# A third PSUM bank for the gathered message pairs of a graph layer

## The chip, the cores and the metric

The kernel runs on one core of one Trainium2 chip. The metric is the device time of one execution in microseconds; lower is better. Engines are called PE (TensorE; PEld is its weight load), DVE (VectorE), ACT (ScalarE), POOL (GpSimd) and SP (SyncE).

## The reference

```python
x = x + gnn(layernorm(x), W, src, dst, edge_weight)   # x is 12500 x 256
x = x + ffn(layernorm(x)[None], ...)[0]               # top-1 of 8 experts, 256 -> 1024 -> 256

def gnn(x, W, edge_row, edge_col, edge_val):          # 200000 edges, sorted by edge_col
    support = x @ W
    msgs = support[edge_col] * edge_val[:, None]
    return segment_sum(msgs, edge_row, num_segments=12500)
```

The change touches the gather `support[edge_col]`.

## The kernel before

The work runs in stages. The edges, sorted by the node that they read, are cut into 112 chunks. A front part finds for every edge its bucket of 128 target nodes and its place; beside that, `support` is computed and stored to HBM as two float32r parts of each row. Then comes the **message stage**, the one of the change; after it the sum over buckets (`sum_buckets`, line 1651 on PE), the routing, and the expert layers.

In the message stage each chunk has 16 columns of 128 message slots, `CW` = 16, so 8 pairs of columns. Loops run over 28 iterations of four chunks (`turns`, `CITER` = 28, `CU` = 4), the first and the last of them unrolled outside the loop. For chunk s the engines do this:

- SP (`windows`, line 520) loads the 128 support rows that the chunk's edges can point to into `win[:, k]`, one of four slots, k being s modulo 4. It waits until the gather of chunk s - 4 in that slot is done (`g_m`), so that a load is issued three chunks ahead of its use.
- PE (`permute`, line 1597) sorts the chunk's edge fields into slots by 14 small matmuls into bank 0. It waits for DVE's `select` of that chunk.
- DVE (`fields`, lines 1012 to 1020) reads bank 0 and writes the fields into `dstc`, `put` and the tail of the message rows `msg`. `msg` has four chunk slots, and `fields` first waits until the rows sent from this slot four chunks ago have left (`g_sent[k]`).
- PE (`spread`, line 1608) broadcasts `dstc` into banks 1 to 4 by 16 matmuls. DVE (`place_messages`, line 1037) turns each of the four banks into one quarter of the one-hot tile `oht` (`g_oht`).
- PE (`gather`, line 1619) multiplies one-hot columns with the window: per pair of columns four matmuls of 128x256 into one bank, the two float32r parts summed there. `gather(s, k, q)` does pairs 2q and 2q + 1 and raises `g_m` by one for each pair.
- ACT (`evict`, line 1374) copies each finished pair, 128x512 float32, from PSUM to `msg` and raises `g_msg`.
- POOL (`send_rows`, line 683) sends four message planes a chunk, each of two pairs, by an indirect DMA of 128 rows of 4128 bytes to `bounce` in HBM, once both pairs have been evicted; rows without a place are left out by the bounds check. After the last chunk it waits for all sends, and then starts to fetch for the sum (line 701).

The order on PE is written out by hand in `messages`:

```python
permute(s + 1, (k + 1) % 2)
pe.wait_ge(g_win[k], it * 16 + 16)
gather(s, k, 0)
gather(s, k, 1)
gather(s, k, 2)
spread(s + 1, (k + 1) % CU)
gather(s, k, 3)
```

On DVE one turn is: the four `oht` quarters of chunk s, `fields(s + 1)`, `select(s + 2)` (lines 994 to 1004). The pairs alternate between banks 5 and 6, so a pair may start only when the pair two before it has been evicted; the wait is

```python
since(pe, g_msg, s * (CW // 2) + pair - 1)
```

Bank 7 is used in other stages, by `HB` of the expert layers and by the placing of rows (line 1574), and lies idle in the message stage.

Of the kernel before, what the change touches and what calls it, by code (L numbers as in the profile page):

```python
# [5 lines left out]
def bass_gnn_then_top1_ffn(  # L6
# [23 lines left out]
    ACT = mybir.ActivationFunctionType  # L30
# [3 lines left out]
    N, D = x.shape  # L34
# [33 lines left out]
    CW = PL * K4  # L68
# [42 lines left out]
    with ctx:  # L111
# [3 lines left out]
        def sem(name):  # L115
            return ctx.enter_context(nc.semaphore(name))
# [54 lines left out]
        def sb_in(stack, name, shape, dt=f32):  # L171
            return stack.enter_context(nc.sbuf_tensor(name, shape, dt))
# [76 lines left out]
        oht = sb_in(chunk, "oht", [P, 2, CW, P], f32r)  # L249
# [4 lines left out]
        def oh2(slot):  # L254

            return msg[:, 2 * BPL + slot // 2, slot % 2 * K4 * P:(slot % 2 + 1) * K4 * P].rearrange("p (k m) -> p k m", k=K4)
# [26 lines left out]
        ps = ctx.enter_context(nc.psum_tensor("ps", [P, 8, 512], f32))  # L283
# [59 lines left out]
        g_msg = sem("g_msg")  # L343
# [64 lines left out]
        def since(eng, semaphore, count):  # L408

            if isinstance(count, int) and count <= 0:  # L410
                return
            eng.wait_ge(semaphore, count)
# [20 lines left out]
        def turns(eng, n, body):  # L433

            body(0)
            with eng.Fori(1, n - 1) as it:
                body(it)
            body(n - 1)
# [852 lines left out]
        def _(act):  # L1291
# [76 lines left out]
            with act.If(is_local > 0):  # L1368
                def evict(it):
                    for k in range(CU):  # L1370
                        s = it * CU + k
                        for pair in range(CW // 2):
                            act.wait_ge(g_m, s * (CW // 2) + pair + 1)
                            nc.scalar.activation(msg[:, k * PL + pair // 2, pair % 2 * 2 * D:(pair % 2 + 1) * 2 * D],  # L1374
                                                 ps[:, 5 + pair % 2, :], ACT.Copy).then_inc(g_msg, 1)
                turns(act, CITER, evict)
            with act.Else():
                with act.Fori(0, TILES) as s:
# [105 lines left out]
        def _(pe):  # L1484

            pe.wait_ge(s_const, 31)
            for c in range(TC):
# [5 lines left out]
                for n, table in enumerate((srcR, dstR, wR)):  # L1493
                    done = nc.tensor.transpose(ps[:, 1 + c % 2, n * P:(n + 1) * P], table[:, c, :], ident[:, :])
# [96 lines left out]
            with pe.If(is_local > 0):  # L1591
                def permute(s, r):
                    pe.wait_ge(g_sel, s + 1)

                    since(pe, g_fld, s)
                    for t in range(CT):
                        done = nc.tensor.matmul(ps[:, 0, 0:5 * CW].rearrange("p (n c) -> p n c", n=5), sel[:, r, t, :],  # L1597
                                                fld[:, r, :, t, :], start=t == 0, stop=t == CT - 1)
                    done.then_inc(g_perm, 1)

                def spread(s, k):

                    pe.wait_ge(g_fld, s + 1)
                    for q in range(PL):
                        since(pe, g_oht, (s - 1) * PL + q + 1)
                        for i in range(K4):
                            c = q * K4 + i
                            done = nc.tensor.matmul(ps[:, 1 + q, i * P:(i + 1) * P], dstc[:, k, c:c + 1].to_broadcast([P, P]),  # L1608
                                                    ident_b[:, :], start=True, stop=True)
                        done.then_inc(g_bc, 1)  # L1610

                def gather(s, k, q):
                    pe.wait_ge(g_oht, s * PL + q + 1)
                    for pair in range(2 * q, 2 * q + 2):

                        since(pe, g_msg, s * (CW // 2) + pair - 1)
                        for i in range(2):
                            for part in range(2):
                                done = nc.tensor.matmul(ps[:, 5 + pair % 2, i * D:(i + 1) * D], oht[:, k % 2, pair * 2 + i, :],  # L1619
                                                        win[:, k, part * D:(part + 1) * D], start=part == 0, stop=part == 1)  # L1620
                        done.then_inc(g_m, 1)

                permute(0, 0)
                spread(0, 0)

                def messages(it):
                    last = isinstance(it, int) and it == CITER - 1
                    for k in range(CU):
                        s = it * CU + k
                        more = not (last and k == CU - 1)  # L1630
                        if more:
# [5 lines that stand above are left out]
                        if more:  # L1637
                            spread(s + 1, (k + 1) % CU)
                        gather(s, k, 3)
                turns(pe, CITER, messages)  # L1640

                def sum_buckets(it):
                    for i in range(BU):
                        b = it * BU + i

                        since(pe, h_xr, b - 1)
                        for j in range(BPL):
                            slot = i % 2 * BPL + j
                            pe.wait_ge(h_oh, b * BPL + j + 1)
                            for k in range(K4):  # L1650
                                done = nc.tensor.matmul(ps[:, i % 2, 0:D], oh2(slot)[:, k, :], msg[:, slot, k * D:(k + 1) * D],  # L1651
                                                        start=j == 0 and k == 0, stop=j == BPL - 1 and k == K4 - 1)
                            done.then_inc(h_y, 1)
                turns(pe, BITER, sum_buckets)
# [139 lines left out]
```

## Time and profile before

| | before |
|---|---|
| median of 3 runs | 2924.32 us (2923.45 to 2925.93) |
| the profiled execution | 2929.55 us |
| its span, first to last instruction | 2927.7 us |
| mean granted TensorE clock | 0.939 |
| PE busy in the span | 2590.8 us (88%) |
| DVE busy | 2284.7 us (78%) |
| POOL busy | 1385.3 us (47%) |
| ACT busy | 1077.7 us (37%) |
| HBM read and written | 351.44 MB and 376.23 MB |

A matmul's end is modelled, and consecutive matmuls overlap: the time that a row of matmuls takes is read from the starts of what follows on PE, not from the sum of durations. Weight loads overlap matmuls. The indirect DMA instruction of POOL is the making of its descriptors; the transfer runs afterwards on the DMA engines. Of the DMA engines a stretch shows the mean busy share of the 16 and the GB/s that they moved. Their share can pass 1, as the packets of two queues overlap.

### The profile page before, as it was taken

Reading aid. Unit: us, or ns where it says so; the run is one execution under the profiler, and the core shown is the slowest. Engines: PE = TensorE matmul, PEld = TensorE weight load, DVE = VectorE, ACT = ScalarE, POOL = GpSimd, SP = SyncE. Lnnn points to the kernel's source line nnn. Section 1 sums busy time; section 2 is a strip of 40 time slices with the busy share of each in tenths; the row PEclk is TensorE's granted clock in tenths of the full one; section 3 lists DMA queues with packets and bytes.
Section 4 is the critical chain, followed back from the end, with each engine's and each line's share of the span. In section 5 each row is a group of like instructions: output and inputs, shape, how many; then the busy total and the mean of one; then the engine's idle time right before and its main releaser. Section 6 shows DMA issues by size and latency. Waiting matters only on the chain.

```text
span 2927.7 us, 61999 instructions
## 1 busy us (share of the span) xinstructions
PE 2590.8 (88%) x18931; PEld 2308.4 (79%) x18932; DVE 2284.7 (78%) x6094; ACT 1077.7 (37%) x2261; POOL 1385.3 (47%) x1365
## 2 busy tenths in 40 slices
PE   5747777799999999979999999999997899999996
PEld 5736666688888888878888888888897788888895
DVE  6978998788888888778888888888654576766775
ACT  1224444466666666600000000000164545544552
POOL 1012222466666666655555555555367334332333
PEclk9978999899999999989999999999955999999998
DMA  9993332799999999999888888888662222221221
GB/s 315 404 355 114 113 113 101 263 356 353 363 357 358 356 358 358 348 365 338 267 267 267 266 265 261 269 265 265 223 219 76 90 80 76 74 67 34 79 74 39
DMA packets 277504, 674.18 MB, mean 230 GB/s; under 512 B 44619, under 2 KB 112860, under 8 KB 277327
## 3 DMA queue, kind: packets, MB, share of 16 engines
q0 software_dynamic: 145920, 469.77, 45.3%
q1 hardware_dynamic: 131407, 202.33, 20.0%
q8 instruction: 77, 1.26, 0.2%
q14 instruction: 100, 0.82, 0.1%
HBM read 351.44 MB, written 376.23 MB: 249 GB/s over the span
## 4 chain that ended last, share of the span: by engine, by line
PE 76%; ACT 8%; DVE 7%; issue 4%; DMA 3%; DVEq 2%; POOL 1%; ACTq 0%; SPq 0%; POOLq 0%
PE ps L1651 29%; PE ps L1619 13%; PE ps L1755 8%; PE ps L1742 6%; ACT msg L1374 5%; PE ps L1608 4%; PE ps L1551 3%; PE ps L1704 2%; PE ps L1506 2%; PE ps L1582 2%; PE ps L1597 2%; PE ps L1688 1%; DMA xin<-in_x_dram 1%; ACT h L1456 1%; ACT hT L1462 1%
## 5 line engine op out<-in xcount | busy, mean ns | idle before, releaser
L1651 PE MATMUL ps<-msg 128*128 128x256 f32 x3920 | 847.8, 380 | 15.9 <-DVE msg L1074 15.9
L1651 PEld LDWEIGHTS ps<-msg 128*128 128x128 f32 x3920 | 747.6, 191 | 115.9 <-DVE msg L1074 16.2
L701 POOL DMA_INDIRECT msg<-bounce,take_ring x490 | 489.9, 1000 | 355.9 <-issue 354.8
L683 POOL DMA_INDIRECT bounce<-msg,put x448 | 484.0, 1080 | 242.2 <-issue 134.9
L1619 PE MATMUL ps<-win,oht 128*128 128x256 f32 x3584 | 542.5, 294 | 48.8 <-ACT msg L1374 48.8
L1374 ACT ACTIVATE msg<-ps 128x512 f32<-128x512 f32 x896 | 487.1, 595 | 238.5 <-PE ps L1619 238.5
L1074 DVE TENSOR_SCALAR msg<-iota,codes,msg 128x128 f32<-128x128 f32 x1960 | 552.1, 356 | 18.6 <-DVE codes L1070 0.8
L1619 PEld LDWEIGHTS ps<-win,oht 128*128 128x128 f32 x3584 | 457.7, 190 | 94.2 <-ACT msg L1374 85.6
L1037 DVE TENSOR_SCALAR oht<-ps,iota_p 128x512 fp32r<-128x512 f32 x448 | 305.4, 745 | 117.5 <-PE ps L1608 117.5
L1295 ACT ACTIVATE sd<-ve 128x7 f32<-128x7 f32 x28 | 6.0, 214 | 884.4 <-DVE ve L802 884.4
L1755 PE MATMUL ps<-w2p,hT 128*128 128x256 f32 x2304 | 298.9, 290 | 14.4 <-DVE hT L1248 14.0
L1755 PEld LDWEIGHTS ps<-w2p,hT 128*128 128x128 f32 x2304 | 286.6, 196 | 24.1 <-DVE hT L1248 22.1
L1742 PE MATMUL ps<-fxT,w1p 128*128 128x512 f32 x1152 | 273.2, 397 | 14.7 <-issue 11.6
L775 POOL DMA_INDIRECT out_dram<-res,fidx x128 | 141.1, 1103 | 297.5 <-DVE res L1272 238.1
L664 POOL TENSOR_TENSOR sout<-swhole,sout 128x256 fp32r<-128x256 f32 x98 | 75.6, 771 | 433.3 <-ACT swhole L1325 433.3
L1742 PEld LDWEIGHTS ps<-fxT,w1p 128*128 128x128 f32 x1152 | 219.5, 192 | 61.6 <-issue 12.3
L1456 ACT ACTIVATE h<-ps,b1s 128x512 f32<-128x512 f32 x192 | 133.0, 693 | 266.9 <-PE ps L1742 211.2
L1248 DVE TENSOR_TENSOR hT<-h,hT 128x512 fp32r<-128x512 f32 x192 | 128.0, 691 | 114.0 <-ACT hT L1462 111.2
L849 DVE TENSOR_TENSOR ohb<-iota_bh,key 128x1372 f16<-128x1372 f16 x224 | 193.2, 899 | 7.1 <-PE ps L1506 4.3
L1070 DVE TENSOR_SCALAR codes<-msg,used 128x4 f32<-128x4 f32 x490 | 119.3, 243 | 63.9 <-DMA msg<-bounce,take_ring 41.7
L1462 ACT ACTIVATE hT<-ps,b1s 128x512 fp32r<-128x512 f32 x192 | 132.9, 692 | 0.0
L750 POOL DMA_INDIRECT buf<-xr,slots x98 | 96.0, 980 | 70.5 <-DVE slots L1193 45.6
(224 smaller groups left out, 3158.8 us busy)
## 6 DMA issues: line engine op xcount, KB each, us to landing
bounce<-zero SPq DMA_DIRECT2D x13, 3612.0 KB, 33.7
win<-support_dram SPq DMA_DIRECT2D x112, 256.0 KB, 5.8
support_dram<-sout SPq DMA_DIRECT2D x14, 1792.0 KB, 6.6
buf<-zero SPq DMA_DIRECT2D x13, 1280.0 KB, 14.6
fin_rows<-buf SPq DMA_DIRECT2D x32, 520.0 KB, 3.8
xin<-in_x_dram SPq DMA_DIRECT2D x13, 896.0 KB, 5.1
xr<-in_x_dram SPq DMA_DIRECT2D x13, 896.0 KB, 19.8
out_dram<-xr SPq DMA_DIRECT2D x13, 896.0 KB
```

What stands on the lines that cost most here:

```text
L683: pool.indirect_dma_start(out=bounce, out_offset=bass.IndirectOffsetOnAxis(ap=put[:, k, r:r + 1], axis=0), in_=msg[:, k * PL + r, :], in_o ...
L701: pool.indirect_dma_start(out=msg[:, slot, :], out_offset=None, in_=bounce, in_offset=bass.IndirectOffsetOnAxis(ap=take_ring[:, i // GB, i ...
L849: nc.vector.tensor_tensor(halved(ohb[:, r, :, :]), twice(iota_bh[:, :], BLOCKS), along(key2[:, bass.ds(c * CT, CT), :], BLOCKS), ALU.is_eq ...
L1037: nc.vector.tensor_scalar(oht[:, k % 2, q * K4:(q + 1) * K4, :].rearrange("p c m -> p (c m)"), ps[:, 1 + q, :], iota_p[:, 0:1], None, ALU. ...
L1074: done = nc.vector.tensor_scalar(oh2(slot)[:, k, :], iota_1[:, :], codes[:, i % 2, j, k:k + 1], msg[:, slot, K4 * D + K4 + k:K4 * D + K4 + ...
L1374: nc.scalar.activation(msg[:, k * PL + pair // 2, pair % 2 * 2 * D:(pair % 2 + 1) * 2 * D], ps[:, 5 + pair % 2, :], ACT.Copy).then_inc(g_m ...
L1456: nc.scalar.activation(h32[:, f % 4, :], ps[:, HB[f % 4], :], ACT.Relu, bias=b1s[:, bass.ds(e, 1), f])
L1462: nc.scalar.activation(hT[:, 0, f, :], ps[:, HB[f % 4], :], ACT.Relu, bias=b1s[:, bass.ds(e, 1), f]).then_inc(f_hs, 1)
L1619: done = nc.tensor.matmul(ps[:, 5 + pair % 2, i * D:(i + 1) * D], oht[:, k % 2, pair * 2 + i, :], win[:, k, part * D:(part + 1) * D], star ...
L1651: done = nc.tensor.matmul(ps[:, i % 2, 0:D], oh2(slot)[:, k, :], msg[:, slot, k * D:(k + 1) * D], start=j == 0 and k == 0, stop=j == BPL - ...
L1742: last = nc.tensor.matmul(ps[:, HB[f % 4], :], w1p[e][:, a, k, f * P:(f + 1) * P], fxT[:, b, k, :], start=k == 0 and a + b == 0, stop=k == ...
L1755: last = nc.tensor.matmul(ps[:, 5 + i // 2, i % 2 * D:(i % 2 + 1) * D], hT[:, a, f, i * P:(i + 1) * P], w2p[e][:, b, f, :], start=f == 0 a ...
```

## The change

The pairs of a chunk go through banks 5, 6 and 7 by pair number modulo 3, on PE and on ACT. The count of evictions that PE waits for follows: pairs 3 to 7 wait for the eviction of the pair three before. As a chunk has 8 pairs and starts at bank 5 again, pair 0 still waits for the pair two before it (pair 6 of the chunk before, bank 5), and pair 1 for pair 7 (bank 6); pair 2 waits for pair 5 of the chunk before (bank 7).

```diff
--- before.py
+++ after.py
@@ -1372,7 +1372,7 @@
                         for pair in range(CW // 2):
                             act.wait_ge(g_m, s * (CW // 2) + pair + 1)
                             nc.scalar.activation(msg[:, k * PL + pair // 2, pair % 2 * 2 * D:(pair % 2 + 1) * 2 * D],
-                                                 ps[:, 5 + pair % 2, :], ACT.Copy).then_inc(g_msg, 1)
+                                                 ps[:, 5 + pair % 3, :], ACT.Copy).then_inc(g_msg, 1)
                 turns(act, CITER, evict)
             with act.Else():
                 with act.Fori(0, TILES) as s:
@@ -1613,10 +1613,10 @@
                     pe.wait_ge(g_oht, s * PL + q + 1)
                     for pair in range(2 * q, 2 * q + 2):
 
-                        since(pe, g_msg, s * (CW // 2) + pair - 1)
+                        since(pe, g_msg, s * (CW // 2) + (pair - 2 if pair > 2 else (-1, 0, -2)[pair]))
                         for i in range(2):
                             for part in range(2):
-                                done = nc.tensor.matmul(ps[:, 5 + pair % 2, i * D:(i + 1) * D], oht[:, k % 2, pair * 2 + i, :],
+                                done = nc.tensor.matmul(ps[:, 5 + pair % 3, i * D:(i + 1) * D], oht[:, k % 2, pair * 2 + i, :],
                                                         win[:, k, part * D:(part + 1) * D], start=part == 0, stop=part == 1)
                         done.then_inc(g_m, 1)
```

## Rows read from the trace of the kernel before

**Rows 1.** Busy time by stretch: stretch, length, engines' busy us, PEclk, DMA share, GB/s

```profile
539.00:1244.00 705.00, 655.93 (x6870) 601.13 (x6866) 580.12 (x1322) 484.08 (x891) 481.47 (x446) 1.00 0.96 356
1244.00:1249.65 5.65, 0.00 (x0) 0.00 (x0) 0.00 (x0) 0.00 (x0) 1.05 (x2) 0.58 0.43 169
1259.00:2106.00 847.00, 846.94 (x3917) 747.19 (x3918) 720.44 (x2815) 2.72 (x13) 482.71 (x483) 1.00 0.83 276
```

**Rows 2.** Groups of instructions of the message stage, 531 to 1249 us

```profile
L1374 ACT ACTIVATE msg<-ps 128x512 f32<-128x512 f32 x896 | 487.1, 595 | 238.5 <-PE ps L1619 238.5
L683 POOL DMA_INDIRECT bounce<-msg,put x448 | 484.0, 1080 | 242.2 <-issue 134.9 <-ACT msg L1374 107.3
L1619 PEld LDWEIGHTS ps<-win,oht 128*128 128x128 f32 x3584 | 457.7, 190 | 94.2 <-ACT msg L1374 85.6 <-issue 8.6
L1037 DVE TENSOR_SCALAR oht<-ps,iota_p 128x512 fp32r<-128x512 f32 x448 | 305.4, 745 | 117.5 <-PE ps L1608 117.5
```

**Rows 3.** Timeline of one chunk of the message stage, from 908.15 us

```profile
908.15 1.19 PE L1619 MATMUL ps<-win,oht 128*128 128x256 f32 x8
908.91 1.09 ACT L1374 ACTIVATE msg<-ps 128x512 f32<-128x512 f32 x2 [0.46 <-PE ps L1619]
909.56 1.22 PE L1619 MATMUL ps<-win,oht 128*128 128x256 f32 x8 [0.22 <-ACT msg L1374]
910.85 1.45 POOL L683 DMA_INDIRECT bounce<-msg,put  x1 [0.58 <-issue]
910.99 1.23 PE L1619 MATMUL ps<-win,oht 128*128 128x256 f32 x8 [0.20 <-ACT msg L1374]
912.06 1.07 PE L1608 MATMUL ps<-ident_b,dstc 128*128 128x128 bf16 x16
912.93 1.19 PE L1619 MATMUL ps<-win,oht 128*128 128x256 f32 x8
913.69 1.09 ACT L1374 ACTIVATE msg<-ps 128x512 f32<-128x512 f32 x2 [0.84 <-PE ps L1619]
913.97 0.68 PE L1597 MATMUL ps<-fld,sel 128*128 128x80 bf16 x14
```

**Rows 4.** POOL's sends around a pause, timeline of POOL alone

```profile
714.74 1.44 POOL L683 DMA_INDIRECT bounce<-msg,put  x1 [0.59 <-issue]
718.71 0.97 POOL L683 DMA_INDIRECT bounce<-msg,put  x1 [2.52 <-ACT msg L1374]
...
722.17 0.97 POOL L683 DMA_INDIRECT bounce<-msg,put  x1 [0.30 <-issue]
...
732.33 0.96 POOL L683 DMA_INDIRECT bounce<-msg,put  x1 [0.30 <-issue]
```

**Rows 5.** DMA queues in the message stage, 531 to 1244 us: packets, MB, share

```profile
DMA packets 80087, 251.75 MB, mean 353 GB/s; under 512 B 11993, under 2 KB 11993, under 8 KB 80078
q0 software_dynamic: 64131, 222.60, 82.3%
```

**Rows 6.** Stretches of the message stage behind three pauses of POOL, as rows 1

```profile
725.07:744.06 18.99, 17.74 (x188) 16.26 (x188) 15.85 (x37) 13.05 (x24) 14.13 (x14) 1.00 0.97 371
889.54:908.53 18.99, 17.74 (x188) 16.26 (x188) 15.81 (x37) 13.05 (x24) 14.15 (x14) 1.00 0.98 375
1054.06:1073.05 18.99, 17.74 (x188) 16.27 (x188) 15.80 (x37) 13.05 (x24) 14.09 (x14) 1.00 0.98 368
902.20:908.53 6.33, 5.91 (x64) 5.42 (x64) 5.27 (x13) 4.35 (x8) 4.36 (x5) 1.00 0.98 383
1060.39:1066.72 6.33, 5.91 (x64) 5.42 (x64) 5.27 (x13) 4.35 (x8) 4.95 (x5) 1.00 0.97 361
```

**Rows 7.** Stretches outside the message stage with the fastest transfers, as rows 1

```profile
75.00:100.00 25.00, 23.07 (x462) 22.21 (x459) 24.56 (x32) 8.68 (x36) 0.00 (x0) 1.00 1.02 404
1260.00:1300.00 40.00, 40.00 (x182) 35.09 (x181) 34.81 (x130) 0.00 (x0) 23.61 (x24) 0.98 1.05 392
```

**Rows 8.** The window loads, line 520, all 112

```profile
DMA to landing us min/median/max: 2.8/5.8/6.3
```


## The prediction

> **What bounds the kernel now.** The change touches the message stage alone, so I read the stretches first. From 539 to 1244 us, 705 us, the 16 DMA engines are busy 0.96 of the time and move 356 GB/s; PE's matmuls cover 655.93 us of it [rows 1]. What stands behind, the sum over buckets, has PE busy 846.94 of 847.00 us and no part in the change [rows 1]. A stretch alone does not say whether PE or the DMA engines set the pace: both look nearly full.
>
> Second, the groups of instructions with their waits. PE's weight loads for the gather wait 85.6 us for the evictions of line 1374 [rows 2]. Nobody is shown to wait for a transfer: DVE's largest wait, 117.5 us, is for PE [rows 2]. So PE is what sets the pace, and the DMA engines follow with little room.
>
> Third, the timeline of one chunk. The eight matmuls of pairs 0 and 1 start at 908.15, those of pairs 2 and 3 at 909.56, those of 4 and 5 at 910.99, the spread at 912.06, pairs 6 and 7 at 912.93, the next permute at 913.97 [rows 3]. Two pairs that wait for nothing take 913.97 - 912.93 = 1.04 us, 0.52 a pair. Pairs 0 and 1 take 909.56 - 908.15 = 1.41, pairs 2 and 3 take 1.43. Hence two waits a chunk, of 0.37 and 0.39 us. A chunk lasts 6.33 us: 4 x 1.04, 0.87 for the spread, 0.50 for the permute, 0.76 waits, which is 6.29 with the spread's start read 0.03 late.
>
> **The change part by part.** What the wait is made of: pair 0 starts at 908.15, its eviction starts at 908.91, lasts 0.60 [rows 2] and PE starts pair 2 0.05 after, at 909.56 [rows 3]. A bank is thus taken for 1.41 us. Two banks at 0.52 us a pair give 1.04, three give 1.56. With three, pairs 3 to 7 find their bank free with 0.15 us to spare. So the two waits end, and PE alone would save 0.76 x 112 = 85 us, against 85.6 in the group [rows 2].
>
> Pairs 0 and 1 keep their distance of two. Between them and pairs 6 and 7 stands the permute. Pair 6 starts at 912.93, its eviction ends at 913.69 + 0.60 = 914.29, and pair 0 starts at 913.97 + 0.50 = 914.47, so 0.18 us are left [rows 3]; the same for pair 7. None of it moves when the earlier waits go. I cost it at nothing; the cover is the 14 permute matmuls, and without it the two would wait 1.41 - 1.04 = 0.37 us. Pair 2 has the longest distance, five pairs. ACT has 8 x 0.55 = 4.4 us of work a chunk, as two evictions take 1.09 [rows 3], and keeps up with 5.57. No instruction, wait or register sum is added: the same eight waits stand in each chunk.
>
> What is late next, for a PE chunk of 6.33 - 0.76 = 5.57 us:
>
> DVE: it idles 117.5 / 112 = 1.05 us a chunk, all before the spread [rows 2], so it needs 5.28 us. Not the bound.
>
> POOL: with its messages waiting it sends every (732.33 - 722.17) / 8 = 1.27 us [rows 4]. Some sends last 1.45 in place of 0.96 [rows 3]; over all 448 that is 484.0 - 448 x 0.965 = 52 us [rows 2], 0.46 a chunk. So 4 x 1.27 + 0.46 = 5.54. There are four pauses in the stage, one every 104 sends, each like the one before 718.71, where 2.52 us stand in place of 0.30 [rows 4]: 9 us, 0.08 a chunk. Sum 5.62 us, a saving of 0.71 x 112 = 79 us at most. This takes the place of PE's 85.
>
> The DMA engines: 356 x 705 = 251.0 MB go through in the stage [rows 1], by queue 222.60 of 251.75 MB are rows sent by POOL [rows 5]. A chunk has 2.25 MB. At 5.57 us a chunk they would have to move 404 GB/s. The trace shows what they do when pressed: behind each pause POOL sends at its own pace for some eleven sends, 0.497 MB each 1.27 us or 391 GB/s, with the window loads on top, which are the rest, 251.75 - 222.60 = 29 MB in 713 us or 41 GB/s [rows 4, 5]. The stretches of three chunks behind three pauses carry 371, 375 and 368 GB/s at shares of 0.97 and 0.98; single chunks in them 361 at the least and 383 at the most [rows 6]. That is less than was asked, so they were near their limit. Mean 371; brought to a share of 1.00 it is 380. **I take 375**, between the two. Outside the stage 404 and 392 stand at shares of 1.02 and 1.05 [rows 7], with fills of zeros and with reads mixed in, other work than scattered rows of 4128 bytes; they are the upper end, 361 the lower.
>
> At 375 the 251.0 MB take 669 us in place of 705, so **36 us less**, a chunk of 6.01. By the ends: at 361, 695 us, 10 less; at 383, 655 us, 50 less; at 392, 640 us, 65 less; at 404, 84 less, where POOL's 79 stops it. How it would show: rows pile up in POOL's queue, the message slots come free late, DVE waits in front of `fields` for the sends of four chunks ago, its select and PE's permute and spread stand behind it, and evictions no longer hold PE. PE's idle time is then as large as before, with another releaser. The pauses cost nothing there, as the pile covers them. The pile, at most four slots, is sent at the end of the stage; it is inside the sum of bytes, and so is the present last stretch of 5.65 us [rows 1].
>
> A rule speaks against the change. The stage moves 356 GB/s now, and the chunks behind the pauses 371 [rows 1, 6]. The Trainium skill, DMA: Bandwidth & Descriptors, section Where 436 GB/s comes from, holds that between HBM and SBUF the HBM side binds at about 358 GB/s. By that rule the sum would be 0 us gained, not 36; the trace disagrees, with 404 GB/s in one stretch [rows 7].
>
> The profiled execution took 2929.55 us, 5.2 above the median of 2924.32. 2929.55 - 36 = 2893.6 for it, and 2888 for a median.
>
> **The rivals.** B, no limit in the DMA engines. Three banks give PE its 85 us and POOL holds it at 79: 2845. For it: 392 and 404 GB/s [rows 7], and that a deeper queue keeps all 16 engines supplied. Against it: 371 to 375 for three chunks in a row with POOL pressing [rows 6]. Chance 0.10.
>
> C, the transfers are at their limit now. Then every bit that PE gains is waited for in `fields`, and the time stays 2924. For it: a share of 0.96 [rows 1]. Against: 371 on average behind the pauses, 383 in one chunk [rows 6], and no wait for a transfer [rows 2]. Chance 0.08. It is where the page's rule would lead.
>
> D, slower. In POOL's queue of scattered rows, a pile that never empties makes the transfers disturb each other and the window loads, and the rate falls. It decides below 356 GB/s. At 345, which I set 16 under the lowest single chunk, 251.0 MB take 728 us, 23 more: 2947. For it: chunks at the same share of 0.97 to 0.98 range from 361 to 383, so the rate depends on what runs beside [rows 6]. Against: none of these chunks is under 356. A window load lands in at most 6.3 us [rows 8] and is issued three chunks, 17 us, ahead, so it has to become nearly three times as slow before PE waits. Chance 0.05.
>
> E, the change does not do what it says. Pairs 0 and 1 still have two banks; if their 0.18 us of room is not real, the wait comes back there and nothing is gained, 2924. Chance 0.03. If only half came back, PE would still save 43 us, more than the DMA engines let through.
>
> **How the numbers follow.** The likeliest case, A, the limit of the DMA engines, has 0.74 and gives 2888, its own range 2860 to 2915, the rates of 392 and 361. To leave out no more than 2 in 10 the range goes up to 2925 and takes in C and E; B at 2845 and D are left out, 0.15 and the edges of A. A measurement tells about 0.2%, 6 us, from no change. A and B are faster, 0.84; C and E the same, 0.11; D slower, 0.05.
>
> **What would show it.** Right: the eviction wait of PE's loads at line 1619 falls from 85.6 us to under 10; the span of the stage falls to about 670 us with 370 to 380 GB/s at a share near 1; DVE's `fields`, line 1015, has a new wait for the sends of line 683, in sum near 0.44 x 112 = 49 us; window loads land later than 5.8 us; the sum of 847 us is the same. Wrong, with B: shares under 1, 390 GB/s or more, POOL back to back. Wrong, with C: 356 GB/s and the wait before `fields` 85 us. With E: the wait at line 1619 stays, now in front of pair 0 or 1.

## The result, and the profile after

The changed kernel takes 2919.45 us (median of 22 runs, 2915.77 to 2923.28) against 2925.07 before (22 runs): a ratio of 0.9979, interval 0.9973 to 0.9986. That is 5.6 us faster; 36 were forecast. The profiled execution spans 2915.0 us.

The groups of instructions of the changed kernel's message stage, 531 to 1249 us (busy, mean ns, idle before and its releasers):

```profile
L683 POOL DMA_INDIRECT bounce<-msg,put x448 | 506.2, 1130 | 207.5 <-ACT msg L1374 135.0 <-issue 72.5
L1374 ACT ACTIVATE msg<-ps 128x512 f32<-128x512 f32 x895 | 462.5, 607 | 232.2 <-PE ps L1619 232.1
L1619 PEld LDWEIGHTS ps<-win,oht 128*128 128x128 f32 x3574 | 442.8, 190 | 17.7 <-ACT msg L1374 13.0 <-issue 1.4
L1037 DVE TENSOR_SCALAR oht<-ps,iota_p 128x512 fp32r<-128x512 f32 x444 | 301.9, 742 | 3.0 <-PE ps L1608 2.4
L1608 PEld LDWEIGHTS ps<-ident_b,dstc 128*128 128x128 bf16 x1776 | 99.4, 98 | 41.2 <-DVE msg L1019 39.6 <-issue 1.0
L1597 PEld LDWEIGHTS ps<-fld,sel 128*128 128x128 bf16 x1540 | 59.8, 100 | 38.0 <-DVE fld L1004 27.1 <-issue 10.4
L1015 DVE CAST dstc<-ps 128x16 bf16<-128x16 f32 x110 | 19.1, 174 | 101.7 <-DMA bounce<-msg,put 100.6 <-issue 1.0
```

The eviction wait of PE's weight loads has gone from 85.6 us to 13.0 (and these 13.0 are not a wait for an eviction, as the timeline below shows), that of DVE for PE from 117.5 to 2.4 [rows 2]. In their place the first instruction of `fields`, line 1015, waits 100.6 us for the sends of POOL. PE's own wait is passed on: for `fields` before the spread (39.6 us in the weight loads of line 1608) and for the select before the permute (27.1 us, line 1597).

One chunk in the changed kernel's timeline:

```profile
908.63 0.17 DVE L1015 CAST dstc<-ps 128x16 bf16<-128x16 f32 x1 [1.00 <-DMA bounce<-msg,put]
909.12 1.07 PE L1608 MATMUL ps<-ident_b,dstc 128*128 128x128 bf16 x16 [0.20 <-DVE msg L1019]
...
910.76 1.08 ACT L1374 ACTIVATE msg<-ps 128x512 f32<-128x512 f32 x2 [1.15 <-PE ps L1619]
911.22 2.72 DVE L1037 TENSOR_SCALAR oht<-ps,iota_p 128x512 fp32r<-128x512 f32 x4
...
911.35 0.68 PE L1597 MATMUL ps<-fld,sel 128*128 128x80 bf16 x14 [0.15 <-DVE fld L1004]
...
912.09 2.94 PEld L1619 LDWEIGHTS ps<-win,oht 128*128 128x128 f32 x24 [0.19 <-ACT msg L1374]
912.09 3.13 PE L1619 MATMUL ps<-win,oht 128*128 128x256 f32 x24
912.86 3.04 ACT L1374 ACTIVATE msg<-ps 128x512 f32<-128x512 f32 x6 [1.01 <-PE ps L1619]
...
914.96 0.17 DVE L1015 CAST dstc<-ps 128x16 bf16<-128x16 f32 x1 [1.03 <-DMA bounce<-msg,put]
```

From one `fields` to the next pass 914.96 - 908.63 = 6.33 us, as before [rows 3]. Pairs 0 to 5 now run through in one piece, 24 matmuls in a row, and DVE stands 1.0 us in front of `fields` each time. So the waits of PE were taken out and the chunk is as long.

The 0.19 us in front of pair 0 at 912.09 carry the name of ACT, but the eviction that pair 0 needs, that of pair 6, ended at 910.76 + 0.60 = 911.36. What ended 0.13 us before 912.09 is DVE's first quarter of `oht` for this chunk, at 911.22 + 0.74 = 911.96, and `gather` waits for it too. In 73 chunks of the stage such a gap of 0.19 us stands in front of pair 0, each time 0.12 to 0.13 us behind the end of that quarter and 0.60 to 0.75 behind the end of the eviction. So the 13.0 us are a wait for DVE, and DVE stands behind the sends.

Stretches of the changed kernel (ends, length, busy us by engine, PEclk, DMA share, GB/s), and POOL at the end of the stage:

```profile
560.00:640.00 80.00, 76.35 (x834) 71.38 (x832) 69.27 (x158) 55.35 (x109) 60.65 (x55) 1.00 0.99 387
700.00:800.00 100.00, 93.30 (x987) 84.84 (x986) 84.08 (x192) 65.25 (x127) 72.04 (x64) 1.00 0.95 358
1232.00:1238.00 6.00, 0.00 (x0) 0.00 (x0) 0.00 (x0) 0.00 (x0) 0.00 (x0) 0.50 0.06 25
```

```profile
1226.95 0.96 POOL L683 DMA_INDIRECT bounce<-msg,put  x1 [0.30 <-issue]
1239.74 1.04 POOL L701 DMA_INDIRECT msg<-bounce,take_ring  x1 [11.83 <-issue]
```

Two things are to be seen. Early in the stage, 560 to 640 us, the transfers run at 387 GB/s and a share of 0.99; from 700 us on they run at 358 and 0.95, with everybody waiting for them. And at the end POOL makes its last send at 1226.95 us, but the last byte of the sends lands at 1238.18, and the fetch, which waits for it, begins at 1239.74. From 1232 to 1238 us the DMA share is 0.06: one engine in sixteen. It moves 25 GB/s by itself; the packets of the trace there are five sends' worth of 8 rows each, back to back, 1.31 us a send. Before, the last send ended at 1245.58 and the last byte landed at 1248.18, with no engine left behind. From the end of POOL's first send instruction to the last byte the stage takes 709.7 us before and 704.5 after: these 5.2 us are the gain. The sum over buckets is as it was, 847.9 us in line 1651.

The late engine shows in the middle of the stage too. Each send raises its semaphore by 16, and the trace has the time of every rise; a chunk has four sends, so 64 rises. The medians over the chunks 50 to 80 whose 64 rises are all in the trace, in us from the start of the chunk's first send:

| | chunks | 56th | 60th | 61st | 62nd | 63rd | 64th |
|---|---|---|---|---|---|---|---|
| before | 22 | 9.5 | 9.6 | 9.7 | 9.8 | 10.3 | 11.7 |
| changed kernel | 19 | 9.7 | 10.2 | 14.3 | 16.1 | 17.6 | 19.0 |

In the changed kernel fifteen sixteenths of a chunk's rows have landed after 10.2 us, and then four rises come one by one, one for each send: one engine in sixteen, some 9 us behind the others. `fields` needs all 64.

### The profile page after: what moved, and what is told of

It reads as the page before. It is cut to its first block, busy times and chain, and to the rows that moved or that the text cites. A ratio compares the mean times of both kernels' runs of the same rounds, so it can differ in the third digit from the quotient of the medians.

```text
span 2915.0 us, 61998 instructions
## 1 busy us (share of the span) xinstructions
PE 2579.2 (88%) x18931; PEld 2297.4 (79%) x18932; DVE 2287.7 (78%) x6094; ACT 1052.9 (36%) x2261; POOL 1409.3 (48%) x1365
## 4 chain that ended last, share of the span: by engine, by line
PE 61%; DMA 15%; DVE 8%; issue 7%; ACT 5%; DVEq 2%; POOL 1%; ACTq 0%; SPq 0%; POOLq 0%
PE ps L1651 29%; DMA bounce<-msg,put 13%; PE ps L1755 8%; PE ps L1742 6%; PE ps L1551 3%; PE ps L1704 2%; PE ps L1506 2%; ACT msg L1374 2%; PE ps L1582 2%; PE ps L1619 2%; PE ps L1688 1%; DMA xin<-in_x_dram 1%; ACT hT L1462 1%; ACT h L1456 1%; PE ps L1574 1%
## 5 line engine op out<-in xcount | busy, mean ns | idle before, releaser
L1651 PE MATMUL ps<-msg 128*128 128x256 f32 x3920 | 847.9, 380 | 24.5 <-DVE msg L1074 24.5
L683 POOL DMA_INDIRECT bounce<-msg,put x448 | 506.2, 1130 | 207.5 <-ACT msg L1374 135.0
L1374 ACT ACTIVATE msg<-ps 128x512 f32<-128x512 f32 x896 | 463.0, 607 | 249.1 <-PE ps L1619 249.0
L1619 PE MATMUL ps<-win,oht 128*128 128x256 f32 x3584 | 486.9, 289 | 4.8 <-ACT msg L1374 0.3
L1619 PEld LDWEIGHTS ps<-win,oht 128*128 128x128 f32 x3584 | 444.9, 190 | 17.7 <-ACT msg L1374 13.0
L1755 PE MATMUL ps<-w2p,hT 128*128 128x256 f32 x2304 | 295.5, 288 | 12.8 <-DVE hT L1248 12.6
L1742 PE MATMUL ps<-fxT,w1p 128*128 128x512 f32 x1152 | 275.2, 399 | 14.5 <-issue 11.3
L1608 PE MATMUL ps<-ident_b,dstc 128*128 128x128 bf16 x1792 | 120.4, 221 | 22.1 <-DVE msg L1019 19.6
L1608 PEld LDWEIGHTS ps<-ident_b,dstc 128*128 128x128 bf16 x1792 | 101.1, 98 | 42.9 <-DVE msg L1019 41.3
```

The source lines that it names most:

```text
L683: pool.indirect_dma_start(out=bounce, out_offset=bass.IndirectOffsetOnAxis(ap=put[:, k, r:r + 1], axis=0), in_=msg[:, k * PL + r, :], in_o ...
L1619: done = nc.tensor.matmul(ps[:, 5 + pair % 3, i * D:(i + 1) * D], oht[:, k % 2, pair * 2 + i, :], win[:, k, part * D:(part + 1) * D], star ...
L1742: last = nc.tensor.matmul(ps[:, HB[f % 4], :], w1p[e][:, a, k, f * P:(f + 1) * P], fxT[:, b, k, :], start=k == 0 and a + b == 0, stop=k == ...
L1755: last = nc.tensor.matmul(ps[:, 5 + i // 2, i % 2 * D:(i % 2 + 1) * D], hT[:, a, f, i * P:(i + 1) * P], w2p[e][:, b, f, :], start=f == 0 a ...
```

## The experiments

Three explanations stand against each other, and the expectations call them by letters. Theory S: one slow DMA engine. Theory T: the total rate of the 16 engines. Theory R: the time that a send takes from its issue until its slot is free, against four message slots.

The tables below give, beside time and ratio, the period of a chunk (from the starts of POOL's sends, chunks 50 to 80; 6.328 us before, 6.310 in the changed kernel) and the rate from 700 to 800 us.

**First series: is it one DMA engine?** In each send some 7 of 128 rows are left out, the ones without a place, and these are always the last positions, about 121 to 127. Which partition a position lies in is free. The edit trades positions between partitions, by three index tables and nothing else, so that other partitions have the empty rows; every byte of the stage stays (each of these traces has the same 54145 rows moved and 3199 left out, 7.1 a send). Making the tables adds 9 to 65 small instructions of POOL ahead of the stage. The edit, in cuts:

```diff
+    SWAPS = ((28, 120),)          # three_swap7
...
+            for a, b in SWAPS:
+                for to, at in ((a, b), (b, a)):
+                    count(iota_pb[:, to:to + 4], [[1, 4]], base=at)
+                    count(iota_r[:, to * PL:(to + 4) * PL], [[1, 4 * PL]], base=at * PL)
...
+            link(nc.vector.tensor_scalar(planeno[:, :, :], planeno[:, :, :], moved[:, 0:1], None, ALU.add))
```

`moved` holds the same trade for `planeno`, which runs over partitions. The other kernels of this kind have another list in `SWAPS`.

The groups of partitions by which I moved rows come from the Trainium skill, DMA: Bandwidth & Descriptors, section The descriptor swizzle: a transfer of 128 partitions gives group 8 * (p // 64) + (p // 4) % 8 to one engine, so group 4 is partitions 16-19 and 48-51. The Trainium skill, the same page, section Latency and other measured facts, holds engines 7 and 15 to be usually slower than the others. So group 7 came first, with group 3 as the control; group 15, which holds positions 124 to 127, has some four empty rows in each send already.

three_swap7:


> Three banks as in the change, and message positions 28-31 and 120-123 trade partitions. The positions left empty, about 7 of 128 in each send, are the last ones; so partitions 28-31 now send about 1 row in place of 4, and no byte is added or saved in the stage. Theory S (one of the 16 DMA engines, the one that serves partitions 28-31 and 60-63, is slower than the others and sets the pace of 6.31 us a chunk): it gets some 12 rows of 4128 bytes less a chunk, about 2 us, the next limit is 5.6 to 6.0 us a chunk, so 35 to 75 us less than the changed kernel, 2845 to 2885 us, and the lone engine of the last 7 us before the fetch is gone. Theory T (the total rate of the 16 engines, 357 GB/s): same bytes, same time, 2919 us. Theory R (four message slots are too few for the latency of a send): 2919 us.

three_swap3:


> Three banks and a trade of partitions 12-15 with 120-123, the control. Theory S: another DMA engine is relieved, the slow one keeps its eight full rows, so 2919 us within 4 us and the lone engine stays at the end. If this gains as much as three_swap7, it is no single engine but the evenness of the load (theory T would have to be mended). Theories T and R: 2919 us.

two_swap7:


> The kernel before with two banks, and the same trade of partitions 28-31 and 120-123. Theory S: the evictions still hold PE at 6.33 us a chunk, so 2925 us within 4 us, a ratio of 1.000; the slow engine was just not limiting. If it gains as three_swap7 does, the third bank has no part in it. Theories T and R: 2925 us.

| | median us | ratio | period | alone at the end |
|---|---|---|---|---|
| three_swap7 | 2922.1 | 0.9985 (0.9976 to 0.9995) | 6.314 | one engine, 8 rows a send |
| three_swap3 | 2921.45 | 0.9989 (0.9979 to 0.9998) | 6.315 | one engine, 8 rows a send |
| two_swap7 | 2924.37 | 0.9999 (0.9990 to 1.0009) | 6.328 | none |

Group 7 is not the one, nor group 3. By themselves the runs spoke as much for theory T.

**How much hangs on the transfers.** three_nowin and two_nowin leave most of the window load out, so that the gather reads stale windows:

```diff
-                        sp.dma_start(win[:, k, :].bitcast(f32), support_dram[bass.ds(at, P), :]).then_inc(g_win[k], 16)
+                        if isinstance(it, int) and it == 0:
+                            sp.dma_start(win[:, k, :].bitcast(f32), support_dram[bass.ds(at, P), :]).then_inc(g_win[k], 16)
+                        else:
+                            sp.dma_start(win[0:16, k, 0:2].bitcast(f32), support_dram[bass.ds(at, 16), 0:2]).then_inc(g_win[k], 16)
```

three_nowin:


> Three banks, and from the fifth chunk on the window load moves 16 times 8 bytes in place of 256 KB, so the gather reads stale windows (the output is not the reference's). All theories of a transfer limit: 29 MB and 0.7 to 1.1 us of an engine's time a chunk go; theory S: 4 x 1.31 = 5.24 us a chunk on the slow engine, then POOL at 5.62 us sets the pace, 79 us less than before, about 2845 us. Theory T: 222.6 MB at 357 GB/s are 624 us, 81 less, about 2844 us. Theory R (latency of a send against four slots): the send still takes as long, under 20 us gained, 2900 us or more.

two_nowin:


> Two banks, and from the fifth chunk on the window load moves 16 times 8 bytes in place of 256 KB, so the gather reads stale windows (the output is not the reference's, and the stages behind have other data; only the message stage is compared). With the transfers relieved, this against three_nowin (period 5.82 us) is what the third bank gives by itself. Theory S and T alike: evictions hold PE at 6.33 us a chunk. If it is 5.82 too, the eviction wait was never a limit.

The whole times, 2820.57 and 2882.54 us, hold other data in the routing and the experts and are not compared. In the stage the period is 5.817 us with three banks and 6.328 with two, and from the end of the first send instruction to the last byte 651.3 and 709.8 us. Their stretches from 700 to 800 us, three_nowin first:

```profile
700.00:800.00 100.00, 98.40 (x1071) 92.08 (x1070) 90.76 (x211) 71.37 (x139) 78.98 (x70) 1.00 0.87 344
```

```profile
700.00:800.00 100.00, 93.57 (x988) 85.81 (x987) 83.07 (x189) 68.58 (x127) 68.55 (x64) 1.00 0.79 316
```

So with 29 MB less to move the third bank gives 58.5 us in the stage, and two banks give nothing back for the relief: the eviction wait was the bound of the kernel before. But 5.82 is not the 5.62 that was expected, and three_nowin still ends with one engine alone, at a mean share of 0.87 over all. In the middle of its stage 60 of a chunk's 64 rises are there after 8.3 us and the last four at 9.9, 11.3, 12.8 and 14.2 (medians of 30 chunks). A total rate as the limit would have left no engine behind and a share near 1. Theory R, a send's latency against four slots, asked for less than 20 us gained; the stage is 53.2 us shorter than the changed kernel's 704.5, where theory S had 79 and T 81, so R is out.

**Second series: which engine?** The eight mostly empty positions trade partitions one by one, with one partition in each of eight groups:

```diff
+    SWAPS = ((16, 120), (20, 121), (24, 122), (28, 123), (80, 124), (84, 125), (88, 126), (92, 127))   # spread_bit2
```

> Three banks; the 8 message positions that are mostly empty, 120 to 127, trade partitions one by one with partitions 4, 12, 20, 28, 68, 76, 84 and 92. All bytes of the stage stay. The groups of partitions are taken as four and four: group e holds the partitions p with 8 * (p // 64) + (p // 4) % 8 = e; here the odd groups are relieved by about one row of 128 in a send each. The look is at the chunk's period in the middle of the stage (6.31 us in the changed kernel, from the starts of POOL's sends) and at the DMA engine that is alone at the end. Theory S (one slow DMA engine, of a fixed group): a row less in four sends is 0.4 to 0.65 us, so the period falls to 5.9 or less where the slow group is odd, and stays 6.31 where it is even. Theory T (total rate of the engines): 6.31 in all four kernels of this kind.

> As spread_bit0, with the groups 2, 3, 6, 7, 10, 11, 14 and 15 relieved (partitions 8, 12, 24, 28, 72, 76, 88, 92). Theory S: a period of 5.9 us or less if the slow group is among them, 6.31 if not; together the four kernels of this kind name one group of 16. Theory T: 6.31.

> As spread_bit0, with the groups 4 to 7 and 12 to 15 relieved (partitions 16, 20, 24, 28, 80, 84, 88, 92). Theory S: a period of 5.9 us or less if the slow group is among them, 6.31 if not. Theory T: 6.31.

> As spread_bit0, with the groups 8 to 15 relieved (partitions 64, 68, 72, 76, 80, 84, 88, 92). Theory S: a period of 5.9 us or less if the slow group is among them, 6.31 if not. Theory T: 6.31. If all four fall alike, it is the evenness of the load and not one engine that counts.

| | groups relieved | one run, us | period | rows a send of the engine alone |
|---|---|---|---|---|
| spread_bit0 | odd | 2918.07 | 6.281 | 8 |
| spread_bit1 | 2, 3, 6, 7, 10, 11, 14, 15 | 2920.08 | 6.304 | 8 |
| spread_bit2 | 4 to 7, 12 to 15 | 2907.7 | 6.122 | 7 |
| spread_bit3 | 8 to 15 | 2920.01 | 6.302 | 8 |

The run of the kernel before beside them took 2926.27. Only spread_bit2 moved, and in it alone the engine left at the end shows 7 rows and one left out per send in the trace. Relieved by bit 2 and by none of the others is group 4. The period fell by 0.19, short of the 0.4 or more that was expected. That fits 7.1 rows left out in a send: position 120, which partition 16 got, can be empty in only a part of them. In how many was not counted. spread_bit0's 0.03 stays unexplained.

**Third series: group 4 relieved.**

```diff
+    SWAPS = ((16, 120), (48, 124))   # three_free4, two_free4
+    SWAPS = ((16, 124),)             # three_half4
```

three_free4:


> Three banks, and the mostly empty positions 120 to 127 trade partitions with 16-19 and 48-51 (group 4), which the kernels of the last kind point to. Group 4 then sends about 1 row of 128 in each send in place of 8, the other groups 8 each. Theory S (the DMA engine that serves these partitions is the slow one): the lone engine at the end is gone, the period goes from 6.31 to the next limit, 5.7 to 6.0 us, and the whole to 2855 to 2890 us, ratio 0.976 to 0.988. Theory T (total rate): 2919 us.

two_free4:


> Two banks as before, and the same trade with group 4. Theory S: PE, held by two banks, sets 6.33 us a chunk by itself, so 2925 us, ratio 1.000 within 0.001. A gain here would say that the slow engine held the kernel before as well, and that the third bank's part is smaller than three_free4 shows.

three_half4:


> Three banks, and only positions 124-127 trade with partitions 16-19. Group 4 sends 4 rows in place of 8, groups 14 and 15 keep some of their room. Theory S: about the same as three_free4, 2855 to 2890 us; a little faster if the group of partitions 92-95 and 124-127, which this one gives 8 rows like three_free4, were not the next limit. Theory T: 2919 us.

The last three runs were made with the cause half open, to tell the engine from the partitions and to have a control with as many rows moved:

three_half48:


> Three banks, and positions 124-127 trade with partitions 48-51, the other four of group 4, in place of 16-19. Theory E (the DMA engine that serves both blocks of group 4 is what is slow): it also has 4 rows in place of 8 in each send, so as three_half4, ratio 0.984, within 0.003. Theory P (reading partitions 16-19 is what is slow, whoever does it): 16-19 still send all their rows, so as the changed kernel, ratio 0.998.

three_half5:


> Three banks, and positions 124-127 trade with partitions 20-23, the neighbours, group 5: the control to three_half4 with the same number of rows moved. Theory E with group 4: ratio 0.998 as the changed kernel, the lone engine with eight full rows at the end. Theory T (evenness over all groups): 0.984.

three_half4_120:


> Three banks, and positions 120-123 trade with partitions 16-19; positions 124-127 stay in partitions 124-127. Group 4 then sends about 5 rows in place of 8, group 14 all 8, group 15 keeps 4 empty ones. If the fall behind of three_half4 in its last third (period 6.00 us after 5.85) comes from group 15 with its 8 rows, this one stays at 5.85 or less to the end, ratio 0.983 or better. If it comes from the groups in general or from group 14, it is like three_half4 or worse, 0.984 to 0.988.

| | trade | median us | ratio | period | GB/s |
|---|---|---|---|---|---|
| two_free4 | 16-19 and 48-51, two banks | 2924.91 | 1.0003 (0.9993 to 1.0012) | 6.331 | 358 |
| three_free4 | the same, three banks | 2891.18 | 0.9887 (0.9872 to 0.9902) | 6.125 | 385 |
| three_half4 | 16-19 with 124-127 | 2877.01 | 0.9842 (0.9828 to 0.9855) | 5.853 | 387 |
| three_half48 | 48-51 with 124-127 | 2875.79 | 0.9837 (0.9813 to 0.9861) | 5.844 | 387 |
| three_half4_120 | 16-19 with 120-123 | 2877.48 | 0.9825 (0.9792 to 0.9858) | 5.851 | 389 |
| three_half5 | 20-23 with 124-127 | 2918.07 | 0.9971 (0.9959 to 0.9984) | 6.291 | 361 |

three_free4's rate is of its first half; from 900 to 1000 us it is 369. Four rows a send taken from group 4, from either of its blocks, end 47 to 50 us under the kernel before; four taken from its neighbour end 8 under it. So it is the engine that serves both blocks (theory E), which also bears out the grouping by the swizzle, and not the reading of partitions 16-19 (theory P), nor evenness in general (theory T). Whether it is the engine itself or something else that only these eight partitions share, the runs do not tell apart. In all, the runs were made on three chips, numbered 3, 8 and 11; group 4 was found on 8 and gave the gain on 11 and 3.

Stretches of three_half4:

```profile
560.00:640.00 80.00, 79.69 (x891) 77.08 (x891) 74.90 (x174) 60.00 (x118) 62.63 (x58) 1.00 1.00 389
700.00:800.00 100.00, 97.08 (x1042) 90.03 (x1040) 88.71 (x200) 69.12 (x135) 73.23 (x69) 1.00 0.99 387
900.00:1000.00 100.00, 97.55 (x1060) 91.12 (x1057) 89.79 (x205) 70.36 (x138) 78.01 (x70) 1.00 0.99 387
1100.00:1180.00 80.00, 77.37 (x828) 71.56 (x827) 69.36 (x161) 55.72 (x109) 56.86 (x53) 1.00 0.97 374
1196.00:1198.00 2.00, 0.00 (x0) 0.00 (x0) 0.00 (x0) 0.00 (x0) 0.00 (x0) 0.50 0.08 31
```

The same bytes now pass at 387 GB/s and a share of 0.99 for most of the stage. And its groups:

```profile
L1642 PEld LDWEIGHTS ps<-win,oht 128*128 128x128 f32 x3584 | 445.0, 190 | 17.0 <-ACT msg L1397 12.2 <-issue 1.6
L1038 DVE CAST dstc<-ps 128x16 bf16<-128x16 f32 x111 | 19.3, 174 | 59.4 <-DMA bounce<-msg,put 59.4
```

`fields` still waits, 59.4 us, about as much as was forecast (49). In the middle of the stage this is the limit of the transfers as a whole, 2.26 MB a chunk in 5.85 us: of a chunk's 64 rises the 56th comes after 13.4 us, the 60th after 14.8 and the last after 16.5 (medians of 24 chunks 50 to 80), so all engines are nearly as late as the last. three_free4 holds 5.885 us for the first half and 6.125 after: with groups 14 and 15 at eight full rows and group 4 nearly empty, three engines are left behind at the end (a share of 0.20 from 1206 to 1209 us, about three of 16). three_half4 falls back to 6.02 over chunks 80 to 110. three_half4_120 was to tell whether group 15 is the next slow one, as it leaves that group its empty rows; it goes at 5.91 there, and three_half48, which gives group 15 eight full rows as three_half4 does, at 5.93. So no next slow group is shown, nor can the three ratios be told apart.

## Why the prediction was wrong in size

**What bounds the kernel now: right.** two_nowin and two_free4 keep 6.33 us with the transfers relieved. What the text did not see is how close the next limit was: the slow engine needs 6.31 us a chunk, 0.02 under PE's 6.33.

**The two waits and PE's 85 us: right.** The row of the eviction wait fell from 85.6 to 13.0 us, not under 10, but these 13.0 are a wait for DVE's `oht`, so the evictions no longer hold PE, as forecast. Pairs 0 and 1 find their banks free. Before the message slots fill up, PE has no idle time, and a chunk takes 568.70 - 563.31 = 5.39 us, against the forecast 5.57 (stretch and DVE's timeline of the changed kernel):

```profile
560.00:580.00 20.00, 20.00 (x238) 19.64 (x237) 19.10 (x41) 14.97 (x30) 15.43 (x16) 1.00 1.00 386
563.31 0.16 DVE L1015 CAST dstc<-ps 128x16 bf16<-128x16 f32 x1
568.70 0.16 DVE L1015 CAST dstc<-ps 128x16 bf16<-128x16 f32 x1
...
580.29 0.17 DVE L1015 CAST dstc<-ps 128x16 bf16<-128x16 f32 x1 [0.73 <-DMA bounce<-msg,put]
```

**DVE, POOL, and the path of the new wait: right.** DVE stands in front of `fields` for the sends of four chunks ago, select, permute and spread behind it. POOL sends the first ten chunks at 5.55 us each, where 5.62 was worked out. The sum of the wait was put at 49 us and is 100.6; rival C had 85.

**The term that failed: 251.0 MB at 375 GB/s.** "I take 375" stood on stretches of three chunks behind a pause of POOL. They carry 371 on average [rows 6], and the sixteen engines do more than that, 387 to 389, when the load suits them. But a send is complete only when all its engines are, and the mean of sixteen engines does not show the slowest. This one needs 6.31 us a chunk, which makes 357 GB/s of the whole. A stretch of 19 us cannot show it, as four message slots hide that an engine is late. In the changed kernel itself nobody waits for a send until 580.29 us, 48 us after the first one, and the rate stays at 387 GB/s until 640 us and only then falls for good. That the pause of 2.2 us let the late engine catch up in those stretches is likely, not shown. The saving by this term was to be 36 us, a stage of about 670; it is 5.6, a stage of 704.5.

**The rivals.** C, 2924 us with a chance of 0.08, came nearest by number, and its effect is nearly what happened; its cause, all transfers at their limit, is refuted by three_half4. B fell with the share of 0.95 and 358 GB/s. D: the rate did not go below 356, from 700 to 800 us it is 358 and from 1100 to 1200 us 357; whether window loads land later the trace of the changed kernel does not tell. E: pairs 0 and 1 do not wait for their banks; the 13.0 us that seem to say so are DVE's. The time lies in the range; of the 36 us forecast 5.6 came.

**The page's rule** of about 358 GB/s between HBM and SBUF (the Trainium skill, DMA: Bandwidth & Descriptors, section Where 436 GB/s comes from) seems confirmed by the changed kernel's 357 to 358. It is a coincidence: with another placing of the same rows the same stage moves 387 to 389. As the usually slower engines the Trainium skill, the same page, section Latency and other measured facts, names 7 and 15. Here relieving group 7 changed nothing and group 4 is the slow one. Group 15 has eight full rows in three_half4, and the stage goes at 5.85 us a chunk, so it is not slow as group 4 is.

## What to carry to other kernels

A DMA share of 0.95 does not say that 5% are left: look at how the transfers end. Here one engine was busy alone at the end (a share of 0.06); it had been late from 580 us on, and every wait for a whole send waited for it. And where an indirect transfer leaves rows out, put the empty rows where the slow engine would read. Here the third bank without that gave 0.2%, the placing without the third bank nothing, both together 1.6%.

## What the runs showed of the hardware

The rows of a send do not take the same time everywhere: in the stage the engine of group 4 needs 6.31 us for 32 rows of 4128 bytes and its share of a window load, where the others, with as many rows, get through in 5.85 or less (three_half4). The late engine of three_nowin, taken to be the same one, needs 5.82 without the load. Its rises come 1.43 to 1.48 us apart in the stage where no window load stands between them (changed kernel, last three of a chunk; three_nowin, all four), while alone at the end it does 8 rows in 1.31 us, which would be 5.24 for 32. So it is not slow by itself but under load; why it and not its neighbour was not found. With the third bank, a trade of four positions ends 47 us under the kernel before in group 4 and 8 in group 5, where the third bank alone ends 5.6 under it.
